# One general-case fork around the rest of the program, and other homes for the table loads and the second basis sum

**Profiler page.** The page is one execution under the profiler, slowest core; times in us unless marked ns, Lnnn a source line. Parts: engine busy times, 40 slices in busy tenths (PEclk is TensorE's granted clock), DMA queues, the critical chain, the costliest instruction groups (busy, mean ns, idle before and its releaser), DMA issues.

```text
span 1590.7 us, 14358 instructions
## 1 busy us (share of the span) xinstructions
PE 1469.9 (92%) x5653; PEld 865.2 (54%) x5653; DVE 772.1 (49%) x1119; ACT 382.4 (24%) x609; POOL 298.6 (19%) x298
## 2 busy tenths in 40 slices
PE   4877999989999999999999999999999999996676
PEld 2334555556874457844444444447447447645676
DVE  6536599997651213332112144222212114498997
ACT  1132333332222112211001100110110112326786
POOL 2788888700000001101000111000000001100000
PEclk9998899999999999999999999999999999889999
DMA  9986454435310022271200142710000003211011
GB/s 221 302 283 205 139 126 113 118 119 183 128 67 1 0 73 85 83 155 53 62 0 0 40 123 84 164 47 14 0 31 31 0 11 88 75 49 33 33 56 43
DMA packets 58236, 136.75 MB, mean 86 GB/s; under 512 B 19166, under 2 KB 30768, under 8 KB 57523
## 3 DMA queue, kind: packets, MB, share of 16 engines
q1 hardware_dynamic: 25404, 76.33, 15.7%
q0 software_dynamic: 18480, 47.35, 11.4%
q10 hardware_dynamic: 14270, 11.94, 2.8%
HBM read 109.33 MB, written 22.93 MB: 83 GB/s over the span
## 4 chain that ended last, share of the span: by engine, by line
PE 68%; POOL 14%; issue 8%; DVE 7%; DMA 2%; ACT 1%; ACTq 0%; SPq 0%; DVEq 0%; POOLq 0%
PE ps L800 32%; POOL edge_table L660 14%; PE ps L868 12%; PE ps L861 11%; PE ps L874 9%; DVE arena L1779 3%; PE ps L794 2%; DMA arena<-in_L_gnn_basis 1%; DVE arena L1393 1%; PE ps L1013 1%; PE ps L776 1%; PE ps L970 1%; DVE arena L1763 0%; PE ps L1064 0%; ACTq L1075 0%
## 5 line engine op out<-in xcount | busy, mean ns | idle before, releaser
L800 PE MATMUL ps<-arena 128*125 128x512 f32 x1360 | 610.9, 600 | 0.0
L800 PEld LDWEIGHTS ps<-arena 128*125 128x125 f32 x1360 | 249.3, 189 | 283.0 <-issue 282.7
L660 POOL DMA_INDIRECT edge_table<-arena x160 | 221.6, 1385 | 77.8 <-issue 77.8
L868 PE MATMUL ps<-z_rel,wide 125*125 125x512 f32 x800 | 188.7, 396 | 1.6 <-issue 1.6
L861 PE MATMUL ps<-arena 125*125 125x512 f32 x400 | 172.7, 592 | 0.0
L868 PEld LDWEIGHTS ps<-z_rel,wide 125*125 125x125 f32 x800 | 147.4, 185 | 39.9 <-issue 3.5
L874 PE MATMUL ps<-z_sage,counts 125*125 125x512 f32 x600 | 145.5, 401 | 8.4 <-issue 8.4
L1393 DVE SCALAR_TENSOR_TENSOR arena<-arena,att 128x1024 f32<-128x1024 f32 x116 | 142.8, 1279 | 9.9 <-DMA arena<-in_L_gnn_basis 9.6
L1064 PE MATMUL ps<-arena 125*125 125x129 f32 x800 | 102.6, 287 | 38.1 <-DVE arena L1779 37.5
L874 PEld LDWEIGHTS ps<-z_sage,counts 125*125 125x125 f32 x600 | 111.7, 188 | 39.7 <-issue 12.2
L776 PE MATMUL ps<-arena 128*128 128x512 f32 x240 | 116.2, 631 | 17.7 <-DMA arena<-in_L_gnn_basis 9.8
(11 more groups left out here) (196 smaller groups left out, 1272.4 us busy)
## 6 DMA issues: line engine op xcount, KB each, us to landing
arena<-in_L_gnn_basis SPq DMA_DIRECT2D x120, 512.0 KB, 5.1
x_resid<-arena POOLq DMA_DIRECT2D x30, 250.0 KB, 2.7
adj_weight<-arena ACTq DMA_DIRECT2D x50, 122.1 KB
counts<-adj_count POOLq DMA_DIRECT2D x1, 6103.5 KB, 35.2
arena<-adj_weight SPq DMA_DIRECT2D x2, 2929.7 KB
arena<-x_resid POOLq DMA_DIRECT2D x20, 250.0 KB, 3.2
arena<-in_L_gnn_W POOLq DMA_DIRECT2D x4, 1024.0 KB, 7.2
arena<-gat_rows SPq DMA_DIRECT2D x6, 625.0 KB, 5.0
```

What stands on the lines that cost most here:

```text
L660: pool.indirect_dma_start(table_d, bass.IndirectOffsetOnAxis(slot[:, c:c + 1], 0), rec[:, c, :], None, bounds_check=last_slot, oob_is_err= ...
L800: last = pe.matmul(bank, lhsT=hT_tile(g)[:, k, :], rhs=w(k), start=(k == 0), stop=(k == KT - 1))
L868: last = pe.matmul(bank, lhsT=wide[0:P, g % 2, k, r, :], rhs=z_rel[0:P, k, r, s, :], start=(k == 0 and r == 0 and s == 0), stop=(k == NT - ...
```

**Old kernel.**

| what | value |
|---|---|
| time of the profiled execution | 1592.47 us, span 1590.7 us |
| TensorE busy | 1469.9 us (92%) |
| VectorE busy | 772.1 us (49%) |
| GpSimd busy | 298.6 us (19%) |
| mean granted TensorE clock | 0.977 |
| chain that ended last | PE 68%, POOL 14%, issue 8%, DVE 7% |
| one VectorE piece of a basis sum (L1393), two for each half block | 1279 ns |

**Reference program.**

```python
# two RGCN layers: w[r] = sum over 30 bases of att[r,b] * basis[b], each basis 512 x 512
w = jnp.einsum('rb,bio->rio', att, basis)
for r in range(2):
    gate = sigmoid(x_j @ gate_w[r, :, 0]); msgs.append(gate[:, None] * x_j @ w[r])
agg = segment_sum(where(edge_type == 0, msgs[0], msgs[1]), row)
return agg + x @ root + bias
...
# two graph convolutions, three SAGE layers
neigh = segment_sum(h[src], dst) * inv_deg
h = h @ Ws_self[l] + neigh @ Ws_neigh[l] + bs[l]
...
# graph attention, 4 heads
logits = leaky_relu(a_src . h_src + a_dst . h_dst)
attn = exp(logits - seg_max) / segment_sum(exp)
agg = segment_sum(attn * h_dst, src)
```

**Patch.** The table loads move from SyncE's stream to GpSimd's, each issued a few columns into the scatter of the next part. The second basis is no longer summed beside the first basis (38 half blocks by the end of the first layer's products become 30); 23 go beside the aggregation and 7 beside the second layer's root products, which are now one block ahead of the gate and relation products. 12 pairs instead of 14 are done beside the first basis. All that TensorE and VectorE do after the first layer's products is written twice, under one branch on `general` per engine, and the inner branches go. In the attention the score transposes come after the first `spread_scores`, and the first two `smaller` go ahead of the third head's maxima. The diff is shown without re-indentation.

```diff
-SUMS_FIRST = 8
+SUMS_FIRST = 0
 SUMS_PER_TILE = 3
-SUMS_AT = 20
-SUMS_EVERY = 4
-PAIR_AT = 32
-PAIRS_FIRST = 14
+SUMS_AT = 54
+SUMS_EVERY = 2
+SUMS_ROOT = 7
+PAIR_AT = 36
+PAIRS_FIRST = 12
-TABLES_AT = [32, 42, 52]
+TABLE_LAG = 3
...
         def wait_tiles(eng, n):
-            if n <= NT * GAT:
+            if n == NT * (RGCN1 + 1):
+                eng.wait_ge(zact_mm, z_before(CONV0))
+            elif n <= NT * GAT:
...
         sync:
-            def load_table(t):
-                sp.wait_ge(scattered[t], 16 * (columns_before(t + 1) - columns_before(t)))
-                if t >= 2:
-                    sp.wait_ge(table_used, t - 1)
-                sp.dma_start(table[:, t % 2], table_d...)
-                if n in TABLES_AT:
-                    load_table(TABLES_AT.index(n))
-                    if i == 0 and t < NT - len(TABLES_AT):
-                        load_table(len(TABLES_AT) + t)
...
         gpsimd:
+            def load_table(t):
+                pool.wait_ge(scattered[t], 16 * (columns_before(t + 1) - columns_before(t)))
+                if t >= 2:
+                    pool.wait_ge(table_used, t - 1)
+                pool.dma_start(table[:, t % 2], table_d...)
             for t in range(NT):
                 for c in range(columns_before(t), columns_before(t + 1)):
                     pool.indirect_dma_start(table_d, ..., rec[:, c, :], ...)
+                    if t and c == columns_before(t) + TABLE_LAG:
+                        load_table(t - 1)
+            load_table(NT - 1)
...
         tensor:
-            with pe.If(general != 0):
+            def remainder(extra):
+                if extra:
                     ...
-            for n in range(2):
-                pe.wait_ge(hT_ready, NT + n + 1)
-                self_product(RGCN1, n)
-                transpose_tile(RGCN1, NT - 2 + n)
+                for t in range(NT):
+                    pe.wait_ge(hT_ready, NT + t + 1)
+                    self_product(RGCN1, t)
+                    if t < 2:
+                        transpose_tile(RGCN1, NT - 2 + t)
             pe.wait_ge(w2_ready, 1)
             for t in range(NT):
                 gate_product(RGCN1, t)
                 z_product(RGCN1, t, 0)
                 z_product(RGCN1, t, 1)
-                if t >= 2:
-                    self_product(RGCN1, t)
             pe.wait_ge(split_done, splits_before(CONV0))
-            rest_products(RGCN1)
+                if extra:
+                    rest_terms(RGCN1)
...
-                    rest_products(l)
+                        if extra:
+                            rest_terms(l)
...
+                pe.wait_ge(score_row, 2)
             spread_scores(0)
+                for t in range(NT):
+                    last = pe.transpose(ps[0:P, 3, 8 * t:8 * t + 8], score_rows[...], ident[0:8, 0:8])
+                last.then_inc(columns_ready, 1)
             spread_scores(1)
...
+            with pe.If(general == 0):
+                remainder(False)
+            with pe.Else():
+                remainder(True)
...
         vector:
             for m in range(PAIRS_FIRST):
                 next_heat(m)
-                if m % 3 != 2 and m // 3 * 2 + m % 3 < SUMS_FIRST:
-                    sum_basis2(m // 3 * 2 + m % 3)
...
-            late = NBAS - SUMS_PAIRED
+                late = NBAS - SUMS_PAIRED - SUMS_ROOT
+                dve.wait_ge(weights_in, 16 * loads_before(CONV0))
+                for t in range(NT):
+                    if t < SUMS_ROOT:
+                        sum_basis2(NBAS - SUMS_ROOT + t)
+                    self_term(RGCN1, t)
+                    if t == SUMS_ROOT - 1:
                         dve.wait_ge(basis2_used, NBAS)
                         dve.engine_nop().then_inc(w2_ready, 1)
             for t in range(NT):
                 low_part(RGCN1, t, 0)
                 low_part(RGCN1, t, 1)
-                if t >= 2:
-                    self_term(RGCN1, t)
...
             for h in range(HEADS - 1):
+                    if h == 2:
+                        dve.wait_ge(headrow_ready, 2)
+                        smaller(0)
+                        smaller(1)
                 dve.wait_ge(adrow_ready, h + 1)
                 for t in range(NT):
                     tile_top(h, t)
```

More of the change, by code:

```diff
@@ L905, in _ @@
                 next_pair(4)
-            with pe.If(general != 0):
-                pe.wait_ge(pair_act, PAIRS)
-                pe.wait_ge(split_done, splits_before(RGCN1))
[L911 to L930, removed]
@@ L945, in _ @@
[L945 to L948, removed]
-                if t >= 2:
-                    self_product(RGCN1, t)
-            pe.wait_ge(split_done, splits_before(CONV0))
-            rest_products(RGCN1)
[L954 to L975, removed]
-                for t in range(NT):
[L977 to L987, removed]
-                    rest_products(l)
-                for t in range(NT):
[L990 to L1021, removed]
-                    for t in range(NT):
[L1023 to L1029, removed]
-                pe.transpose(ps[0:2 * NT, top_bank(h), 256:256 + P], score2[0:P, h].rearrange("p v t -> p (v t)"),
-                             ident[0:P, 0:P]).then_inc(top_transposed, 1)
@@ L1630, in add_rests @@
-            def add_rests(l):
-                if is_conv(l):
-                    return
-                with dve.If(general != 0):
-                    for t in range(NT):
-                        dve.wait_ge(rest_used, rest_before(l) + (t + 1) * rels(l))
-                        if is_sage(l):
-                            dve.scalar_tensor_tensor(selfs[0:P, t], ps[0:P, 6, :], inv_deg[0:P, t:t + 1], selfs[0:P, t], ALU.mult, ALU.add).then_inc(rest_out, 1)
-                        else:
-                            dve.tensor_tensor(selfs[0:P, t], ps[0:P, 6, :], selfs[0:P, t], ALU.add).then_inc(rest_out, 1)
-                    dve.wait_ge(rest_out, rest_tiles_before(l) + NT)
@@ L1643, in _ @@
-            add_rests(RGCN0)
-            late = NBAS - SUMS_PAIRED
-            for t in range(NT):
-                for n in range(SUMS_PAIRED + late * t // NT, SUMS_PAIRED + late * (t + 1) // NT):
-                    sum_basis2(n)
-                epilogue(RGCN0, t)
-            dve.wait_ge(basis2_used, NBAS)
-            dve.engine_nop().then_inc(w2_ready, 1)
-            dve.wait_ge(weights_in, 16 * loads_before(CONV0))
-            for n in range(2):
-                self_term(RGCN1, n)
@@ L1672, in _ @@
-            dve.wait_ge(node_in, 16)
-            dve.wait_ge(hin_stored, 16 * NT)
-            for l in LAYERS[2:]:
-                dve.wait_ge(weights_in, 16 * loads_before(l + 1))
-                for t in range(NT):
-                    if not is_conv(l):
-                        low_part(l, t)
-                    self_term(l, t)
-                    if l == CONV1 and 2 <= t <= 5:
-                        score_weights(t - 2)
-                    if l == CONV0:
-                        dve.tensor_tensor_reduce(sums[:, t, :], typed[0:P, t, 0, :], typed[0:P, t, 1, :],
-                                                 1.0, 0.0, ALU.add, ALU.add, inv_deg[0:P, t:t + 1]).then_inc(typed_summed, 1)
-                if l == SAGE0:
-                    with dve.If(general != 0):
-                        for k in range(NT):
-                            dve.wait_ge(degree_in, 16 * (k + 1))
-                            dve.tensor_reduce(inv_deg[0:P, k:k + 1], rest_slab[:, :], AX.X, ALU.add).then_inc(degree_used, 1)
-                        dve.wait_ge(degree_used, NT)
-                    step(dve.tensor_scalar(inv_deg[0:P, :], inv_deg[0:P, :], 1.0, None, ALU.max))
-                    step(dve.reciprocal(inv_deg[0:P, :], inv_deg[0:P, :]))
-                add_rests(l)
-                for t in range(NT):
-                    epilogue(l, t)
@@ L1737, in add_head @@
-            def add_head(h):
-                dve.wait_ge(head_scaled, h + 1)
-                x = selfs[0:P, :, h * LAT:(h + 1) * LAT]
-                dve.tensor_tensor(x, scaled, x, ALU.add).then_inc(head_out, 1)
-            def finish_head(h):
-                head_shares(h)
-                b0 = 4 * (h % 2)
-                for t in range(NT):
-                    c0 = (t % 3) * (LAT + 1)
-                    x = selfs[0:P, t, h * LAT:(h + 1) * LAT]
-                    last = dve.scalar_tensor_tensor(x, ps[0:P, b0 + t // 3, c0:c0 + LAT], rden[0:P, t:t + 1], x, ALU.mult, ALU.add)
-                last.then_inc(head_out, 1)
@@ L1753, in _ @@
-            dve.wait_ge(x3_in, 16)
-            dve.wait_ge(headrow_ready, 2)
-            dve.wait_ge(zact_mm, z_before(GAT + 1))
-            def smaller(i):
-                h, k = divmod(i, NT)
-                if k == 0 and h:
-                    dve.wait_ge(headrow_in, 32 * h)
-                near, far_rows = (v[0:P] for v in head_rows[h % 2])
```

(199 more changed lines are left out.)

246 lines of the change are left out of this document (126 added, 120 removed).

**Effect.** The kernel now needs 0.62% less time.

Each kernel was run beside the kernel before on the same chip:

| | median | beside it, before | ratio, 95% interval |
|---|---|---|---|
| changed kernel | 1581.04 us (1578.55 to 1581.29, 4 runs) | 1589.68 us (4 runs) | 0.9938 (0.9923 to 0.9952) |

The account below looks back on a forecast made before the run. Bounds: edge scatter until about 371 us, then TensorE almost without a gap, VectorE in the attention. From 1589.4 us, minus 9 (first stage), minus 7 (branches), plus 2 (attention) gave 1575 us, range 1563 to 1586.

Parts of the forecast that it names:

- the term that was forecast as the largest: First layer up to its aggregation: VectorE splits the last table part near 321 us instead of 329.7, 9 us gained.
- The branches: Middle, ahead of aggregations: three forks costing 8.4 us of issue go, one fork is left at 371 us; gain 7 us.
- a wait for VectorE's last split: Ahead of the second RGCN aggregation: replaces the fork of 1.6 us, as no root product covers this wait any more.
- The first stage: Up to the first aggregation: VectorE, with 20 us less work, waits for the last table part; 9 us gained.
- an unchanged 41 us: From VectorE's split of the last table part to TensorE's first aggregation: these 41 us stay.
- The nine loads that GpSimd now issues: GpSimd's chain of 160 scatters: nine more loads, 0.53 us and about 0.3 of issue each, together 8 us.
- The root block: Second layer: 34 us on TensorE against about 27 on VectorE, so w2 comes in time; nothing either way.
- The attention: Attention's start: the early `smaller` stalls about 6.5 us for head rows, against a 3.67 us gap that goes; loss 2 us.

**Why the prediction was right, and which terms were mis-sized.**

It forecast 1575 us, 14 less than before, and 1581.0 was measured, 8.6 less; the direction and the range held. The main cause of the measured gain is that TensorE no longer branches inside its program: with one outer branch per engine alone the kernel took 1581.1 us beside 1593.4 (ratio 0.9935), and with all the other parts but not that one 1592.9 beside 1593.4 (ratio 1.0005, 0.9988 to 1.0021). The gaps stood on TensorE; VectorE's branches were moved with them and not tried apart. In part the total held by luck: the term that was forecast as the largest hardly came, and the branches gave more than their term.

**The branches: 7 us forecast, 10.7 in the profile.** The prediction had 8.4 us for the three gaps ahead of the SAGE aggregations, less something for the one branch that stays. A fourth gap of 1.6 us, ahead of the second RGCN aggregation, it had replaced by a wait for VectorE's last split, since the root products no longer run there. Every gap went, that wait was 1.6 us, and no gap shows at the branch that stays. From the first aggregation to the last SAGE one the changed kernel took 933.0 us where it had been 943.7. What was missed is what the gaps did beside standing still: with the outer branch alone that stretch shrank by 11.5 us for 9.99 us of gaps. Also missed were the 1.7 us behind the longest gap, where TensorE ran its first 40 matmuls in 11.54 us instead of 9.86, the first 5.5 us of them at a granted clock of 0.58.

**The first stage: 9 us forecast, 3.0 measured and not always that.** This is the step that failed. It said that VectorE, with 20 us less work and an earlier start, would wait for the last table part, split it near 321 us, and be followed by an unchanged 41 us. The work taken from VectorE came back as waiting, 18.0 us for table parts from 200 us on. But it waited for the parts up to the ninth, for that one 6.3 us until 302.6, and not for the tenth. GpSimd issues each load only four columns into the scatter of the next part, and each scatter takes 1.4 us of it and 0.3 between. Behind the ninth part stand 23.65 us of VectorE's own heats and sums before the tenth is split at 326.2, and then the 41.6 us, as before. The last part was taken for the limit, and it was not asked when the part before it comes. With the twelve sums between left out, VectorE did wait for the tenth part, 3.0 us, and split it at 323.4; but TensorE, once it had its first operand from the ninth part at 308.4 us, ran without a gap for 57.0 us to the aggregation, which started only 2.4 us earlier than in the changed kernel. So it is the ninth part that sets the start, with 57 us of TensorE's work behind it, and the wait for the tenth delayed nothing. The nine loads that GpSimd now issues were forecast to cost its scatter 8 us. Its last operation ended between 313.3 and 316.7 us in the five kernels that load so and between 307.3 and 312.1 in the three that load by SyncE, 5 us later in the mean. The start also varies, with the ninth part: 367.9, 368.2, 370.4 and 371.7 us in four profiles with this same first stage, each 65.3 us behind the split of the ninth part; 370.8 and 371.5 in two with the old one. So this part gave between 3.6 us gained and 0.9 lost, and in the totals nothing. With the tables by SyncE again, and the sums still moved, the aggregation started at 365.8 us; no run shows a gain from giving the tables to GpSimd.

**The root block: nothing either way, as forecast.** The root products now run ahead of the second layer's other products, beside the last seven sums. The stretch from the first to the second aggregation is 210.8 us in the changed kernel and 209.7 with the outer branch alone: 1.1 us more, for a wait of 1.6 us for the last split that the root products had hidden.

**The attention: a loss of 2 us forecast, 1.9 measured.** It said that VectorE, sent early to the `smaller` operations, would stand about 6.5 us for head rows that ScalarE has still to copy; it stood 7.7. The first weight product came 7.7 us behind the last head products, and 5.8 with those operations put back.

**The longest gap gave less at the end than it held.** In the changed kernel the last SAGE aggregation starts 13.7 us earlier than before and the first weight product 11.6, so 2.1 us are lost between. 1.9 us of loss are the order in the attention. In the first tiles of that aggregation a transpose waits 2.4 us for VectorE, whose sum waits 3.0 us for the stored x that GpSimd loads; the kernel before has no such wait there, but the 1.7 us of low clock. The rest was not settled: TensorE's granted clock at the attention's start differs between the profiles. In the 25 us from about 1376 us on it was 0.60 and then 0.86 in the changed kernel with the attention's old order, and 0.74 and 0.94 in the 25 us from 1379 us on in the kernel before with the outer branch alone, which has that same order; the first took 133.4 us from the last SAGE aggregation to the first weight product and the second 131.0.

The profiled pair differs by 11.4 us: 3.0 in the first stage, 10.7 in the middle, minus 2.1 to the first weight product, minus 0.2 behind it. The medians differ by 8.6, because the profiled execution of the kernel before, at 1592.47 us, lay 2.8 above the median of 1589.68. That is within what the kernel before does: it ranged from 1588.7 to 1596.6 us over 13 runs beside two of the variants.

**What to carry to other kernels.**

Where a rare general path is kept beside the common one, put the branch around everything that follows, once per engine, rather than at each place: the inner ones cost 12.3 us here between the medians (1593.4 against 1581.1), though none was ever taken the general way. When a stage waits for parts that arrive in sequence, ask for each of the last parts when it comes and how much work must follow it on every engine, not for the last alone. An operation moved ahead of a long loop must have its inputs by then, or the loop inherits its wait.

**What the runs showed of the hardware that was not expected.**

- In one profile of each of two kernels, one branch of four costs much more than the others: 5.6 us against 1.3 to 1.6 ahead of the last SAGE aggregation in the kernel before, and 8.3 against 1.3 to 1.7 ahead of the second RGCN aggregation in the rewritten program with the same four branches. The 8.3 us were seen in an execution 6 us above its kernel's median, so the long gap may belong to the layout of the code or to the execution. Weight loads run in both long gaps (DMA share 0.64 and 0.70). But GpSimd issues such loads 0.3 us into each of the eight gaps, and with the same loads the one ahead of the last SAGE aggregation was 5.6 us in one kernel and 1.3 in the other, so they alone don't explain it. What makes one branch long was not tried and stays open.
- A gap of 5.6 us without a matmul was followed by 5.5 us at a granted clock of 0.58 (1.00 where there is no gap), which added 1.7 us to 40 matmuls. Behind the three gaps of 1.3 to 1.6 us of the same kernel it was 1.00; in the rewritten program with inner branches it was 0.69 behind one of 1.7 us. The Trainium skill, "TensorE: Matmul & The Clock Gate", part 1, has the half rate as the state of an idle engine that activity releases; the rows around the long gap agree.
